# Sixteen attention steps: single transposes behind score pairs, a new order of bias kinds, one value burst per key tile

## The chip, the cores and the metric

The kernel runs on one core of a Trainium2 chip. The metric is device time in microseconds (us) of one execution, as the median of several. The engines are named as in the profile: PE is TensorE (its weight loads are shown apart as PEld), DVE is VectorE, ACT is ScalarE, POOL is GpSimd, SP is SyncE, which here only starts DMAs.

## What is computed

A two-layer model on x of shape (2, 512, 128). The part that this change touches is the first layer's attention: the same input goes through four attentions of 16 heads of 8 columns each. Two of them are full 512 x 512 attentions ("grid", with a bias of minus the distance, and "sem", without one), two are local and are done elsewhere on POOL.

```
gb, rb, eb, sb = _biases(s)                      # gb = -|i - j|, sb = 0
scores = einsum('bqhd,bkhd->bhqk', q, k) / sqrt(dh) + bias
a = softmax(scores, axis=-1)
o = einsum('bhqk,bkhd->bqhd', a, v)              # then the fusion, an FFN and a linear attention
```

## The kernel before

The full attentions are 16 **steps** (STEPS): 2 kinds x 2 batches x 4 groups of 4 heads. A step works on one kind, one batch and one group. Its operands lie in slot `u = step % 4`. In the kernel before, the kind is the step's parity: even steps are **biased** (grid), odd steps are **plain** (sem). `load` on SP fills a slot, `spread_v` on POOL its values.

For each step PE makes the scores twice:

- `score` (L1112) makes scores with queries on the partitions, a **row** of 128 x 512 for each of 16 (query tile, head); a biased row gets two more small products (`score_diag`, L1121). DVE takes each row's maximum (`row_max`, L734). This runs two steps ahead: in step n PE makes the rows of step n+2. The rows go through three PSUM banks, so row r waits until DVE has finished row r-3 (L1109).
- POOL splits the 16 maxima of the step into three bf16 parts (`split`, L348 to L354), PE transposes them (`max_t`, L1183) into bank 7, ACT copies them out (`max_evac`, L479), and SP carries them into the operand (`max_rows`, L254).
- `score_t` (L1135) makes the scores again with keys on the partitions and the maximum already subtracted, one 128 x 512 tile for each of 4 key tiles x 4 heads (biased ones with `score_t_diag`, L1144). ACT takes the exponential of each (L555), through three PSUM banks of its own.
- `weighted` (L1159) multiplies values by exponentials: four heads side by side, each in 32 columns of the array, in f32, 256 queries at a time; two such **half bursts** per key tile. A 33rd column of ones gives the sums. All go into bank 6; ACT copies it out (`o_evac`, L546) one step later; PE transposes it back in four 128 x 128 pieces (`o_back`, L1172) into bank 7; DVE divides by the sums (`o_inv` L741 and `o_norm` L749).

The order of PE's program is written by hand in `step` (L1284). A **pair** (`score_pair`, L1254) is one row of step n+2 and one tile of step n (or of step n+1 in the last key tile), on different halves of the array's rows, so that they run at once. A step has 16 pairs, (key tile, j) from (0, 0) to (3, 3). A half burst of the key tile before stands behind pairs 1 and 3 of each key tile (behind 2 and 3 in key tile 1), `max_t` at the end of key tile 0, `o_back` behind pair (2, 0). Where a pair has a row of one kind and a tile of the other it is called **mixed** here; in the kernel before only the pairs of key tile 3 are mixed.

Waits that the steps below use: `max_t` waits for POOL's split and, since both use bank 7, for `o_norm` (L1179). `o_back` waits for `max_evac` and `o_evac`. DVE's loop over rows is `step_max` (L787): in step n it does row r of step n+2 in turn, with `o_inv(n)` behind row 10 and `o_norm(n)` behind row 11; at n = 4 it does two small operations and at n = 9 one reciprocal behind row 3 for the local attentions.

Of the kernel before, what the change touches and what calls it, by code (L numbers as in the profile page):

```python
# [11 lines left out]
P = 128  # L12
B, S, D = 2, 512, 128
# [4 lines left out]
G = 4  # L18
# [11 lines left out]
OUTS = 16 * 2 * 3  # L30
LOADS = 16 * 2 * 2
STEPS = 2 * B * NG
VW = 32
WARM = 15
WARM_S = 8
# [2 lines left out]
O_AT = (10, 11)  # L38
BULK = 112
HEADS = (1, 0, 3, 2)  # L40
LOC_SOFT = 4
WO_AT, FOLD_AT, MT_AT = 4, 6, 11
TOKENS = 2 * NT + NT // 2
# [9 lines left out]
def program(nc, x, pk_a, pk_b, pk_c, rows, cst_bf, stk_c, out):  # L53
    ctx = ExitStack()
    with ctx:
# [157 lines left out]
        def _(sp):  # L213
# [26 lines left out]
            def load(u, bg):  # L240

                for side in range(2):
                    src = qk_dram[u % 2][side].rearrange("n (p s) d j q -> n s (d j) p q", s=2)
                    for half in range(2):
                        sp.dma_start(stk[HALF * half:HALF * half + DATA, u, side, :, :], src[bg, half]) \
                            .then_inc(load_done[u], 16)
# [58 lines left out]
        def _(gp):  # L305
# [28 lines left out]
            def spread_v(n):  # L334

                u, bg = n % 4, n // 2
                gp.tensor_copy(vb[:, u, :, :, 0:DH].rearrange("p k h c -> p k h c"),
                               vc[:, u % 2, bg].rearrange("p k (h c) -> p k h c", h=G)).then_inc(v_done[u], 1)

            def split(step):  # L340

# [326 lines left out]
        def _(dve):  # L668
# [74 lines left out]
            def o_norm(n, ty, slot):  # L743

                t4d = bank(7).rearrange("p (q h c) -> p q h c", q=QT, c=VW)
                dve.wait_ge(sm["o_rec"], n + 1)
                dst = o_sb[:, ty, :, slot, :].rearrange("p q (h d) -> p q h d", d=DH)
                inv = orec[:, :].rearrange("p (q h) -> p q h", q=QT).unsqueeze(3).broadcast_to([P, QT, G, DH])
                dve.tensor_tensor(dst, t4d[:, :, :, 0:DH], inv, ALU.mult).then_inc(sm["o_norm"], 1)  # L749
# [37 lines left out]
            def step_max(n):  # L787
                ahead = n + 2 < STEPS
                for r in range(4 * G):
                    if ahead:  # L790
                        row_max(n + 2, r)
                    if r == 10:
                        o_inv(n)
                    if r == 11:
                        o_norm(n, (n + 1) % 2, (n + 1) // 2)
                    if n == LOC_SOFT and r == 3:
                        dve.wait_ge(sm["loc_scores"], 1)
                        link(dve.tensor_tensor(lsm[:, :, :], l5[:, 0:4:3, :], l5[:, 1:5:3, :], ALU.max))
                        dve.tensor_tensor(lsm[:, 0, :], lsm[:, 0, :], l5[:, 2, :], ALU.max).then_inc(sm["loc_max"], 1)
                    if n == LOC_SOFT + 5 and r == 3:  # L800
                        dve.wait_ge(sm["loc_sum"], 1)
                        dve.reciprocal(lsm[:, :, :], lsm[:, :, :]).then_inc(sm["loc_inv"], 1)
                    if n == STEPS - 2 and r in T_AT:
                        t = T_AT.index(r)
                        dve.wait_ge(sm["oT"], t + 1)
                        dve.tensor_copy(oT_sb[:, t], bank(t % 2).rearrange("p (i c) -> p i c", i=4)) \
                            .then_inc(sm["oT_sb"], 1)
# [152 lines left out]
            x1_pair(0)  # L960
            gate_logits(1)
            o_inv(STEPS)
            o_norm(STEPS, 1, B * NG)
            early_stats2(0)
            x1_pair(1)
            stats2(0)
# [39 lines left out]
        def _(pe):  # L1006
# [96 lines left out]
            def score(step, r):  # L1103

                u, half, q, pair = step % 4, r % 2, r // G, r % G // 2
                at = HALF * half
                dst = bank(s_bank(step, r))
                if step >= 2:
                    pe.wait_ge(sm["s_max"], 16 * step + r + 1 - (2 if 16 * (step - 2) + r < 2 else 3))  # L1109
                elif half == 0 and 16 * step + r >= 4:  # L1110
                    pe.wait_ge(sm["s_max"], 16 * step + r - 2)
                ins = pe.matmul(dst, stk[at:at + MROW, u, 1, pair, P * q:P * (q + 1)], stk[at:at + MROW, u, 0, pair, :],  # L1112
                                start=True, stop=u % 2 == 1)
                if u % 2 == 1:
                    ins.then_inc(sm["s_ready"], 1)

            def score_diag(step, r, f):

                half, q = r % 2, r // G
                if step % 2 == 0:  # L1120
                    ins = pe.matmul(bank(s_bank(step, r))[:, P * q:P * (q + 1)],  # L1121
                                    ident_h(half, f), diag_h(half, f),
                                    start=False, stop=f == 1)
                    if f == 1:
                        ins.then_inc(sm["s_ready"], 1)

            def score_t(step, kt, h):

                u, half, pair = step % 4, h % 2, h // 2
                at = HALF * half  # L1130
                pos = HEADS.index(h)
                tile = 16 * step + 4 * kt + pos
                if tile >= 3:
                    pe.wait_ge(sm["st_free"], tile - 2)
                ins = pe.matmul(bank(st_bank(step, kt, pos)), stk[at:at + MROW + PARTS, u, 0, pair, P * kt:P * (kt + 1)],  # L1135
                                stk[at:at + MROW + PARTS, u, 1, pair, :], start=True, stop=u % 2 == 1)
                if u % 2 == 1:
                    ins.then_inc(sm["st_ready"], 1)

            def score_t_diag(step, kt, h, f):  # L1140

                half = h % 2
                if step % 2 == 0:
                    ins = pe.matmul(bank(st_bank(step, kt, HEADS.index(h)))[:, P * kt:P * (kt + 1)],  # L1144
                                    ident_h(half, f), diag_h(half, f), start=False, stop=f == 1)
                    if f == 1:
                        ins.then_inc(sm["st_ready"], 1)

            def weighted(step, kt, half):

                u = step % 4
                if half == 0:
                    pe.wait_ge(sm["st_free"], 16 * step + 4 * kt + 4)
                    if kt == 0:
                        pe.wait_ge(v_done[u], step // 4 + 1)
                        pe.wait_ge(sm["o_evac"], step + 1)
                q = slice(S // 2 * half, S // 2 * (half + 1))
                for h in range(G):
                    ins = pe.matmul(bank(6)[VW * h:VW * (h + 1), q], vb[:, u, kt, h, :],  # L1159
                                    a_buf[:, (4 * step + kt) % A_BUFS, h, q], start=kt == 0 and half == 0, stop=kt == QT - 1 and half == 1)  # L1160
                if half == 1:
                    ins.then_inc(sm["a_free"], 1)

            def o_back(n):

                if n + 1 < STEPS:
                    pe.wait_ge(sm["mt_evac"], n + 2)
                else:
                    pe.wait_ge(sm["o_norm"], n)
                pe.wait_ge(sm["o_evac"], n + 1)  # L1170
                for q in range(QT):
                    ins = pe.transpose(bank(7)[:, P * q:P * (q + 1)], oev[:, P * q:P * (q + 1)], ident)  # L1172
                ins.then_inc(sm["ot_ready"], 1)

            def max_t(step):

# [97 lines left out]
                elif n == STEPS - 1 and r in O_AT:  # L1274
                    out_product(O_AT.index(r))

            def weighted_behind(n, kt, half):

                if kt > 0:
                    weighted(n, kt - 1, half)  # L1280
                elif n > 0:
                    weighted(n - 1, QT - 1, half)

            def step(n):  # L1284

                for kt in range(QT):
                    if kt == 0 and n + 2 < STEPS:
                        pe.wait_ge(load_done[(n + 2) % 4], LOADS * ((n + 2) // 4 + 1))
                    score_pair(n, kt, 0)
                    if kt == 2:  # L1290
                        o_back(n)
                    score_pair(n, kt, 1)
                    if kt == 1:
                        score_pair(n, kt, 2)
                    weighted_behind(n, kt, 0)
                    if kt != 1:
                        score_pair(n, kt, 2)
                    score_pair(n, kt, 3)
                    weighted_behind(n, kt, 1)
                    if kt == 0 and n + 1 < STEPS:  # L1300
                        max_t(n + 1)

            for n in range(STEPS):
                step(n)
            for half in range(2):
                weighted(STEPS - 1, QT - 1, half)


            def h_products(b, f):
# [144 lines left out]
def _constants():  # L1454
# [14 lines left out]
        qside[3 * t + 1] = tile == t  # L1469
        qside[3 * t + 2] = (tile == t) * at  # L1470
    stk_c = np.zeros((CROWS, 4, 2, G // 2, S), np.float32)
    for u in (0, 2):
        stk_c[:BIAS, u, 0] = kside[:, None, :]
        stk_c[:BIAS, u, 1] = qside[:, None, :]
    stk_c[BIAS:BIAS + PARTS, :, 0] = 1.0
# [52 lines left out]
```

## Time and profile before

| what | value |
|---|---|
| time, median of 3 runs | 301.3 us (299.95 to 304.47) |
| the profiled execution: time, and span of its instructions | 302.2 us, 300.0 us |
| PE busy | 280.4 us (93%) |
| DVE busy | 235.5 us (79%) |
| ACT busy | 195.7 us (65%) |
| POOL busy | 96.3 us (32%) |
| granted TensorE clock, mean | 0.993 |

The span is from the first to the last instruction of the execution. Busy time is the union of an engine's instructions; matmuls overlap each other, so a busy PE can still be waiting inside. Behind a row of the timeline stands in brackets how long the engine was idle before it and what ended that. The rows below give starts in us from the span's start.

### The profile page before, as it was taken

The page shows a single profiled execution, that of the slowest core. Times are in us where ns is not written, and L with a number is a line of the kernel's source. Part 1 is how long each engine was busy: PE and PEld are TensorE (multiplying, and loading weights), DVE is VectorE, ACT ScalarE, POOL GpSimd, SP SyncE. Part 2 cuts the span into 40 slices and gives each one's busy share as a digit, 9 for nine tenths or more (in the row PEclk, how much of TensorE's full clock was granted, in tenths as well). Part 3 has the DMA queues.
Part 4 walks back from the last instruction along what each step waited for, and adds up shares of the span by engine and source line. Part 5 has one row for each costly group of instructions (what it writes and reads, how often), then busy time and mean ns, then how long its engine had stood idle before and what let it go on. Part 6 is the DMA issues. An engine that isn't in the chain of part 4 may idle for free.

```text
span 300.0 us, 7011 instructions
## 1 busy us (share of the span) xinstructions
PE 280.4 (93%) x2733; PEld 147.3 (49%) x2733; DVE 235.5 (79%) x527; ACT 195.7 (65%) x375; POOL 96.3 (32%) x148
## 2 busy tenths in 40 slices
PE   8789998979999999999989999999999799999765
PEld 4456754533433443433433433434526666676754
DVE  3766697879999999899899899897303879767873
ACT  1585344868888888898896898898694321224430
POOL 4134111019678120132642863446300010313120
PEclk9999999999999999999999999999999999999997
DMA  7996964912101101101110201200000000000002
GB/s 244 221 298 190 359 208 128 260 40 57 55 2 56 57 8 50 56 27 30 56 47 10 56 23 37 56 0 3 4 0 2 0 0 3 0 1 2 0 0 70
DMA packets 17948, 20.39 MB, mean 68 GB/s; under 512 B 1943, under 2 KB 16859, under 8 KB 17503
## 3 DMA queue, kind: packets, MB, share of 16 engines
q1 hardware_dynamic: 17916, 19.96, 22.2%
q8 instruction: 21, 0.34, 0.5%
q14 instruction: 11, 0.08, 0.1%
HBM read 10.84 MB, written 6.82 MB: 59 GB/s over the span
## 4 chain that ended last, share of the span: by engine, by line
PE 72%; DVE 11%; ACT 8%; SPq 4%; issue 2%; DMA 2%; POOLq 0%; POOL 0%; ACTq 0%; DVEq 0%
PE ps L1159 21%; PE ps L1112 15%; PE ps L1135 6%; PE ps L1063 5%; ACT parts L555 4%; PE ps L1172 3%; PE ps L1121 3%; SPq L269 3%; PE ps L1315 2%; PE ps L1144 2%; PE ps L1250 2%; PE ps L1070 2%; PE ps L1012 2%; DMA stk<-mrow 2%; PE ps L1046 2%
## 5 line engine op out<-in xcount | busy, mean ns | idle before, releaser
L734 DVE TENSOR_REDUCE mneg<-ps 128x1 f32<-128x512 f32 x256 | 159.8, 679 | 19.7 <-PE ps L1121 17.0
L555 ACT ACTIVATE parts<-ps 128x512 f32<-128x512 f32 x256 | 137.5, 592 | 27.6 <-PE ps L1144 15.0
L1135 PE MATMUL ps<-stk 63*128 63x512 bf16 x256 | 87.3, 384 | 1.2 <-ACT kv L535 0.7
L1112 PE MATMUL ps<-stk 60*128 60x512 bf16 x256 | 83.8, 383 | 3.5 <-DMA stk<-mrow 1.6
L1159 PE MATMUL ps<-parts,vb 128*32 128x256 f32 x1024 | 81.0, 391 | 0.2 <-ACT oev L546 0.2
L1112 PEld LDWEIGHTS ps<-stk 60*128 60x128 bf16 x256 | 21.1, 93 | 57.5 <-issue 27.2
L1144 PE MATMUL ps<-cb 64*128 64x128 bf16 x256 | 33.4, 215 | 0.0
L348 POOL CAST mprt<-mneg 128x16 bf16<-128x16 f32 x16 | 3.4, 213 | 92.6 <-DVE mneg L734 69.2
L1121 PE MATMUL ps<-cb 64*128 64x128 bf16 x256 | 32.1, 215 | 0.0
L1159 PEld LDWEIGHTS ps<-parts,vb 128*32 128x32 f32 x1024 | 20.6, 108 | 21.8 <-issue 9.9
L1135 PEld LDWEIGHTS ps<-stk 63*128 63x128 bf16 x256 | 22.4, 93 | 9.0 <-ACT parts L555 4.9
L1144 PEld LDWEIGHTS ps<-cb 64*128 64x128 bf16 x256 | 23.0, 95 | 7.6
L1121 PEld LDWEIGHTS ps<-cb 64*128 64x128 bf16 x256 | 21.5, 95 | 9.1
L312 POOL TENSOR_SCALAR rstd<-mv 128x4 f32<-128x4 f32 x8 | 1.8, 231 | 63.4 <-DVE mv L848 58.0
L1063 PE MATMUL ps<-wb,nx 128*128 128x256 f32 x64 | 17.2, 398 | 0.0
L1315 PE MATMUL ps<-kv,wc 128*128 128x512 f32 x32 | 14.8, 599 | 0.0
L1063 PEld LDWEIGHTS ps<-wb,nx 128*128 128x128 f32 x64 | 11.2, 189 | 3.2 <-issue 1.4
L1070 PE MATMUL ps<-cb 128*128 128x256 bf16 x78 | 11.1, 295 | 0.7 <-ACT kv L630 0.7
L370 POOL TENSOR_TENSOR prod<-kv,ql 128x1024 f32<-128x1024 f32 x5 | 11.7, 2364 | 0.0
L546 ACT ACTIVATE oev<-ps 128x512 f32<-128x512 f32 x17 | 10.4, 610 | 1.2 <-PE ps L1159 1.2
L590 ACT ACTIVATE kv<-ps 128x512 f32<-128x512 f32 x8 | 4.8, 595 | 9.2 <-PE ps L1315 9.2
L1172 PE MATMUL ps<-pa,oev 128*128 128x128 f32 x64 | 10.5, 286 | 0.0
(162 smaller groups left out, 369.8 us busy)
## 6 DMA issues: line engine op xcount, KB each, us to landing
kv<-kv SPq DMA_DIRECT2D x2, 896.0 KB
stk<-qk_gk SPq DMA_DIRECT2D x16, 96.0 KB, 2.3
stk<-qk_gq SPq DMA_DIRECT2D x16, 96.0 KB, 2.3
stk<-qk_sk SPq DMA_DIRECT2D x16, 96.0 KB, 2.2
stk<-qk_sq SPq DMA_DIRECT2D x16, 96.0 KB, 2.3
stk<-mrow SPq DMA_DIRECT2D x64, 3.0 KB
wc<-pk_c SPq DMA_DIRECT2D x1, 1024.0 KB, 6.3
qk_gk<-parts SPq DMA_DIRECT2D x2, 384.0 KB, 3.7
```

What stands on the lines that cost most here:

```text
L370: ins = gp.tensor_tensor(pv[:, n], kv[:, n, 0], ql[:, 0 if n < 3 else 1], ALU.mult)
L555: act.activation(a_buf[:, (4 * n + kt) % A_BUFS, h, :], bank(st_bank(n, kt, pos)), ACT.Exp) \
L734: dve.tensor_reduce(mneg[:, step % 2, r:r + 1], bank(s_bank(step, r)), AX.X, ALU.max, negate=True) \
L1063: ins = pe.matmul(dst[:, 256 * half:256 * (half + 1)], side[:, t // QT, P * (t % QT):P * (t % QT + 1)], wb[:, c:c + 256], start=True, stop ...
L1070: pe.matmul(bank(bk)[:, 0:2 * P], ident_b, cb[:, 0:2 * P], start=True, stop=True)
L1112: ins = pe.matmul(dst, stk[at:at + MROW, u, 1, pair, P * q:P * (q + 1)], stk[at:at + MROW, u, 0, pair, :], start=True, stop=u % 2 == 1)
L1121: ins = pe.matmul(bank(s_bank(step, r))[:, P * q:P * (q + 1)], ident_h(half, f), diag_h(half, f), start=False, stop=f == 1)
L1135: ins = pe.matmul(bank(st_bank(step, kt, pos)), stk[at:at + MROW + PARTS, u, 0, pair, P * kt:P * (kt + 1)], stk[at:at + MROW + PARTS, u, 1 ...
L1144: ins = pe.matmul(bank(st_bank(step, kt, HEADS.index(h)))[:, P * kt:P * (kt + 1)], ident_h(half, f), diag_h(half, f), start=False, stop=f ...
L1159: ins = pe.matmul(bank(6)[VW * h:VW * (h + 1), q], vb[:, u, kt, h, :], a_buf[:, (4 * step + kt) % A_BUFS, h, q], start=kt == 0 and half == ...
L1172: ins = pe.transpose(bank(7)[:, P * q:P * (q + 1)], oev[:, P * q:P * (q + 1)], ident)
L1315: pe.matmul(bank(2 + 2 * (n % 2) + k), wc[:, w + P * f:w + P * (f + 1)], nT[:, b, :], start=True, stop=True).then_inc(sm["h_mm"], 1)
```

## The change

Four edits, all in the 16 steps:

1. `KIND = (0, 1, 1, 0)`: the kind is that of slot u, biased, plain, plain, biased, and no longer the step's parity. Step n and step n+2 are now always of different kinds, so in key tiles 0 to 2 every pair is mixed.
2. `weighted` is one burst of 512 columns per key tile, behind pair 1 (behind pair 2 in key tile 1). The second place, behind pair 3, is empty.
3. `o_back` is four single transposes, one behind each of pairs (2, 1), (2, 3), (3, 1) and (3, 3). The last step keeps all four behind (2, 0).
4. `o_inv` and `o_norm` of step n move to step n+1, behind rows 0 and 1.

```
+KIND = (0, 1, 1, 0)
+BACK_AT = ((2, 1), (2, 3), (3, 1), (3, 3))
...
                     if ahead:
                         row_max(n + 2, r)
-                    if r == 10:
+                    if n >= 1 and r == 0:
+                        o_inv(n - 1)
+                    if n >= 1 and r == 1:
+                        o_norm(n - 1, KIND[(n - 2) % 4], n // 2)
+                    if n + 1 == STEPS and r == 10:
                         o_inv(n)
...
-            def weighted(step, kt, half):
+            def weighted(step, kt):
...
                 for h in range(G):
-                    ins = pe.matmul(bank(6)[VW * h:VW * (h + 1), q], vb[:, u, kt, h, :],
-                                    a_buf[:, (4 * step + kt) % A_BUFS, h, q], start=kt == 0 and half == 0, stop=kt == QT - 1 and half == 1)
+                    ins = pe.matmul(bank(6)[VW * h:VW * (h + 1), :], vb[:, u, kt, h, :],
+                                    a_buf[:, (4 * step + kt) % A_BUFS, h, :], start=kt == 0, stop=kt == QT - 1)
+                ins.then_inc(sm["a_free"], 1)
...
+            def o_back(n, q):
+
+                if q == 0:
+                    if n + 1 < STEPS:
+                        pe.wait_ge(sm["mt_evac"], n + 2)
+                    else:
+                        pe.wait_ge(sm["o_norm"], n)
+                    pe.wait_ge(sm["o_evac"], n + 1)
+                ins = pe.transpose(bank(7)[:, P * q:P * (q + 1)], oev[:, P * q:P * (q + 1)], ident)
+                if q == QT - 1:
+                    ins.then_inc(sm["ot_ready"], 1)
...
+            def pair_and_back(n, kt, j):
+
+                score_pair(n, kt, j)
+                if n + 1 < STEPS and (kt, j) in BACK_AT:
+                    o_back(n, BACK_AT.index((kt, j)))
...
-                    score_pair(n, kt, 0)
-                    if kt == 2:
-                        o_back(n)
-                    score_pair(n, kt, 1)
+                    pair_and_back(n, kt, 0)
+                    if kt == 2 and n + 1 == STEPS:
+                        for q in range(QT):
+                            o_back(n, q)
+                    pair_and_back(n, kt, 1)
                     if kt == 1:
-                        score_pair(n, kt, 2)
-                    weighted_behind(n, kt, 0)
+                        pair_and_back(n, kt, 2)
+                    weighted_behind(n, kt)
                     if kt != 1:
-                        score_pair(n, kt, 2)
-                    score_pair(n, kt, 3)
-                    weighted_behind(n, kt, 1)
+                        pair_and_back(n, kt, 2)
+                    pair_and_back(n, kt, 3)
```

The order of PE's instructions shows two places. First key tile 2 of a step. Before, in a plain step, from pair (2, 0): a row (L1112) and a tile (L1135), the four transposes together (L1172), and half bursts (L1159, 32 x 256) behind pairs 1 and 3.

```order
L1112 MATMUL ps<-stk 128x512
L1135 MATMUL ps<-stk 128x512
L1172 MATMUL ps<-pa,oev 128x128 x4
L1112 MATMUL ps<-stk 128x512
L1135 MATMUL ps<-stk 128x512
L1159 MATMUL ps<-parts,vb 32x256 x4
L1112 MATMUL ps<-stk 128x512
L1135 MATMUL ps<-stk 128x512
L1112 MATMUL ps<-stk 128x512
L1135 MATMUL ps<-stk 128x512
L1159 MATMUL ps<-parts,vb 32x256 x4
```

After, from pair (2, 1) of a step with biased tiles and plain rows (lines are renumbered: L1118 row, L1141 tile, L1150 the tile's small products, L1175 transpose, L1163 burst):

```order
L1118 MATMUL ps<-stk 128x512
L1141 MATMUL ps<-stk 128x512
L1150 MATMUL ps<-cb 128x128 x2
L1175 MATMUL ps<-pa,oev 128x128
L1163 MATMUL ps<-parts,vb 32x512 x4
L1118 MATMUL ps<-stk 128x512
L1141 MATMUL ps<-stk 128x512
L1150 MATMUL ps<-cb 128x128 x2
L1118 MATMUL ps<-stk 128x512
L1141 MATMUL ps<-stk 128x512
L1150 MATMUL ps<-cb 128x128 x2
L1175 MATMUL ps<-pa,oev 128x128
```

One transpose now stands right ahead of the burst, the next one alone between two pairs; key tile 3 repeats this.

Second, the end of key tile 0, around `max_t` (L1183). Before, in a plain step, from the half burst behind pair (0, 1):

```order
L1159 MATMUL ps<-parts,vb 32x256 x4
L1112 MATMUL ps<-stk 128x512
L1135 MATMUL ps<-stk 128x512
L1112 MATMUL ps<-stk 128x512
L1135 MATMUL ps<-stk 128x512
L1159 MATMUL ps<-parts,vb 32x256 x4
L1183 MATMUL ps<-cb,mprt 12x128 x4
L1112 MATMUL ps<-stk 128x512
L1135 MATMUL ps<-stk 128x512
```

After, from the burst behind pair (0, 1) (`max_t` is L1187):

```order
L1163 MATMUL ps<-parts,vb 32x512 x4
L1118 MATMUL ps<-stk 128x512
L1141 MATMUL ps<-stk 128x512
L1150 MATMUL ps<-cb 128x128 x2
L1118 MATMUL ps<-stk 128x512
L1141 MATMUL ps<-stk 128x512
L1150 MATMUL ps<-cb 128x128 x2
L1187 MATMUL ps<-cb,mprt 12x128 x4
L1118 MATMUL ps<-stk 128x512
L1141 MATMUL ps<-stk 128x512
L1150 MATMUL ps<-cb 128x128 x2
```

`max_t` stood behind a half burst and now stands alone between two pairs.

## Rows read from the trace of the kernel before

**Rows 1.** The page's chain that ended last, shares of the span by engine.
```profile
PE 72%; DVE 11%; ACT 8%; SPq 4%; issue 2%; DMA 2%; POOLq 0%; POOL 0%; ACTq 0%; DVEq 0%
```

**Rows 2.** Windows from one `o_back` to the next: length, busy time (instructions) per engine, clock, DMA.
```profile
81.64:92.35 10.71, 10.62 (x125) 4.24 (x126) 10.03 (x18) 9.33 (x18) 8.93 (x9) 1.00 0.14 40
92.35:103.49 11.14, 11.14 (x149) 4.92 (x150) 10.69 (x21) 9.56 (x19) 5.43 (x8) 1.00 0.14 39
...
147.18:159.16 11.98, 10.64 (x125) 4.19 (x126) 11.30 (x19) 9.55 (x18) 6.07 (x8) 1.00 0.12 35
```

**Rows 3.** PE's timeline, key tile 2 of a biased step: start, length, line, operation.
```profile
81.14 0.39 PE L1112 MATMUL ps<-stk 60*128 60x512 bf16 x1
...
82.16 0.39 PE L1112 MATMUL ps<-stk 60*128 60x512 bf16 x1
...
82.59 0.64 PE L1159 MATMUL ps<-parts,vb 128*32 128x256 f32 x8
83.16 0.39 PE L1112 MATMUL ps<-stk 60*128 60x512 bf16 x1
...
83.51 0.38 PE L1112 MATMUL ps<-stk 60*128 60x512 bf16 x1
...
84.50 0.39 PE L1112 MATMUL ps<-stk 60*128 60x512 bf16 x1
```

**Rows 4.** PE's timeline, half bursts behind two mixed and then two plain pairs.
```profile
85.15 0.64 PE L1159 MATMUL ps<-parts,vb 128*32 128x256 f32 x8
...
86.38 0.64 PE L1159 MATMUL ps<-parts,vb 128*32 128x256 f32 x8
...
87.49 0.64 PE L1159 MATMUL ps<-parts,vb 128*32 128x256 f32 x8
```

**Rows 5.** PE's timeline, `out_t`: four f32 transposes, then a half burst.
```profile
212.85 0.33 PE L1236 MATMUL ps<-pa,o_sb 128*128 128x128 f32 x1
...
213.23 0.27 PE L1236 MATMUL ps<-pa,o_sb 128*128 128x128 f32 x1
213.43 0.64 PE L1159 MATMUL ps<-parts,vb 128*32 128x256 f32 x8
```

**Rows 6.** PE's timeline, five half bursts back to back at the end.
```profile
229.50 2.37 PE L1159 MATMUL ps<-parts,vb 128*32 128x256 f32 x40
```

**Rows 7.** PE's timeline, a half burst, `max_t` and the next pair.
```profile
99.53 0.64 PE L1159 MATMUL ps<-parts,vb 128*32 128x256 f32 x8
99.99 0.39 PE L1183 MATMUL ps<-cb,mprt 128*12 128x128 bf16 x4
100.31 0.39 PE L1112 MATMUL ps<-stk 60*128 60x512 bf16 x1
```

**Rows 8.** DVE's timeline: row maxima, `o_inv`, `o_norm`, and the local attentions' operations.
```profile
84.31 0.25 DVE L741 RECIPROCAL orec<-ps 128x16 f32<-128x16 f32 x1
84.47 0.63 DVE L734 TENSOR_REDUCE mneg<-ps 128x1 f32<-128x512 f32 x1
...
85.21 7.86 DVE L734 TENSOR_REDUCE mneg<-ps 128x1 f32<-128x512 f32 x13
...
94.18 0.69 DVE L734 TENSOR_REDUCE mneg<-ps 128x1 f32<-128x512 f32 x1 [0.20 <-PE ps L1112]
...
100.51 0.42 DVE L798 TENSOR_TENSOR lsm<-ls 128x256 f32<-128x256 f32 x1
...
155.53 1.74 DVE L802 RECIPROCAL lsm<-lsm 128x256 f32<-128x256 f32 x1
```

**Rows 9.** PE's timeline in a plain step: two rows of scores from key tile 1 on.
```profile
89.66 0.86 PE L1112 MATMUL ps<-stk 60*128 60x512 bf16 x2
90.14 0.39 PE L1135 MATMUL ps<-stk 63*128 63x512 bf16 x1
...
93.76 0.39 PE L1112 MATMUL ps<-stk 60*128 60x512 bf16 x1
```

**Rows 10.** POOL's timeline, the last of the split's four instructions.
```profile
99.10 0.23 POOL L354 TENSOR_TENSOR mprt<-mres,mprt 128x16 bf16<-128x16 f32 x1
```

More of the change, by code:

```diff
@@ L242, in load @@
                 for side in range(2):
-                    src = qk_dram[u % 2][side].rearrange("n (p s) d j q -> n s (d j) p q", s=2)
+                    src = qk_dram[KIND[u]][side].rearrange("n (p s) d j q -> n s (d j) p q", s=2)
                     for half in range(2):
@@ L337, in spread_v @@
                 gp.tensor_copy(vb[:, u, :, :, 0:DH].rearrange("p k h c -> p k h c"),
-                               vc[:, u % 2, bg].rearrange("p k (h c) -> p k h c", h=G)).then_inc(v_done[u], 1)
+                               vc[:, KIND[u], bg].rearrange("p k (h c) -> p k h c", h=G)).then_inc(v_done[u], 1)
             def split(step):
@@ L791, in step_max @@
                         row_max(n + 2, r)
-                    if r == 10:
+                    if n >= 1 and r == 0:
[3 more added lines that the diff above has]
+                    if n + 1 == STEPS and r == 10:
                         o_inv(n)
-                    if r == 11:
-                        o_norm(n, (n + 1) % 2, (n + 1) // 2)
+                    if n + 1 == STEPS and r == 11:
+                        o_norm(n, KIND[(n - 1) % 4], (n + 1) // 2)
                     if n == LOC_SOFT and r == 3:
@@ L962, in _ @@
             o_inv(STEPS)
-            o_norm(STEPS, 1, B * NG)
+            o_norm(STEPS, KIND[(STEPS - 1) % 4], B * NG)
             early_stats2(0)
@@ L1112, in score @@
                 ins = pe.matmul(dst, stk[at:at + MROW, u, 1, pair, P * q:P * (q + 1)], stk[at:at + MROW, u, 0, pair, :],
-                                start=True, stop=u % 2 == 1)
-                if u % 2 == 1:
+                                start=True, stop=KIND[u] == 1)
+                if KIND[u] == 1:
                     ins.then_inc(sm["s_ready"], 1)
@@ L1119, in score_diag @@
                 half, q = r % 2, r // G
-                if step % 2 == 0:
+                if KIND[step % 4] == 0:
                     ins = pe.matmul(bank(s_bank(step, r))[:, P * q:P * (q + 1)],
@@ L1135, in score_t @@
                 ins = pe.matmul(bank(st_bank(step, kt, pos)), stk[at:at + MROW + PARTS, u, 0, pair, P * kt:P * (kt + 1)],
-                                stk[at:at + MROW + PARTS, u, 1, pair, :], start=True, stop=u % 2 == 1)
-                if u % 2 == 1:
+                                stk[at:at + MROW + PARTS, u, 1, pair, :], start=True, stop=KIND[u] == 1)
+                if KIND[u] == 1:
                     ins.then_inc(sm["st_ready"], 1)
@@ L1142, in score_t_diag @@
                 half = h % 2
-                if step % 2 == 0:
+                if KIND[step % 4] == 0:
                     ins = pe.matmul(bank(st_bank(step, kt, HEADS.index(h)))[:, P * kt:P * (kt + 1)],
@@ L1147, in score_t_diag @@
                         ins.then_inc(sm["st_ready"], 1)
-            def weighted(step, kt, half):
+            def weighted(step, kt):
                 u = step % 4
[L1152 to L1157, printed above, removed]
-                for h in range(G):
-                    ins = pe.matmul(bank(6)[VW * h:VW * (h + 1), q], vb[:, u, kt, h, :],
-                                    a_buf[:, (4 * step + kt) % A_BUFS, h, q], start=kt == 0 and half == 0, stop=kt == QT - 1 and half == 1)
[L1161 to L1173, printed above, removed]
+                pe.wait_ge(sm["st_free"], 16 * step + 4 * kt + 4)
+                if kt == 0:
+                    pe.wait_ge(v_done[u], step // 4 + 1)
+                    pe.wait_ge(sm["o_evac"], step + 1)
+                for h in range(G):
+                    ins = pe.matmul(bank(6)[VW * h:VW * (h + 1), :], vb[:, u, kt, h, :],
[11 more added lines that the diff above has]
+                    ins.then_inc(sm["ot_ready"], 1)
             def max_t(step):
@@ L1275, in score_pair, with weighted_behind @@
                     out_product(O_AT.index(r))
-            def weighted_behind(n, kt, half):
+            def weighted_behind(n, kt):
                 if kt > 0:
-                    weighted(n, kt - 1, half)
+                    weighted(n, kt - 1)
                 elif n > 0:
-                    weighted(n - 1, QT - 1, half)
+                    weighted(n - 1, QT - 1)
+            def pair_and_back(n, kt, j):
+                score_pair(n, kt, j)
+                if n + 1 < STEPS and (kt, j) in BACK_AT:
+                    o_back(n, BACK_AT.index((kt, j)))
             def step(n):
@@ L1304, in _ @@
                 step(n)
-            for half in range(2):
-                weighted(STEPS - 1, QT - 1, half)
+            weighted(STEPS - 1, QT - 1)
             def h_products(b, f):
@@ L1471, in _constants @@
     stk_c = np.zeros((CROWS, 4, 2, G // 2, S), np.float32)
-    for u in (0, 2):
+    for u in (0, 3):
         stk_c[:BIAS, u, 0] = kside[:, None, :]
```

## The prediction

> **What bounds the kernel now.** I read the chain of waits first: PE holds 72% of it, DVE 11%, ACT 8% [rows 1]. Then windows from one `o_back` to the next. Two steps, one around each kind, take 10.71 + 11.14 = 21.85 us, so 10.93 per step, and PE is busy in 10.62 and 11.14 of it, DVE in 10.03 and 10.69, ACT in 9.33 and 9.56 [rows 2]. PE sets the pace, but DVE is only some 5% behind it. So two things must be worked out: PE's own work per step, and how often it has to wait for DVE's row maxima.
>
> PE's own work comes from starts in its timeline. Two pairs and a half burst take 1.34 us with biased pairs (83.16 to 84.50 [rows 3]), 1.23 with mixed and 1.11 with plain ones (85.15 to 86.38 to 87.49 [rows 4]). Two biased pairs in a row start 0.35 apart (83.16, 83.51 [rows 3]). So a half burst put between two pairs costs 1.00 - 0.35 = 0.65 (82.16 to 83.16), and `o_back` 1.02 - 0.35 = 0.67 (81.14 to 82.16 [rows 3]). A group of two pairs is worth 0.69 biased, 0.57 mixed, 0.45 plain.
>
> **The bursts (edit 2): -0.9 us of PE per step.** Five half bursts back to back are ten passes of four matmuls in 2.37 us; without the last one's 0.40 that is 0.22 per pass [rows 6]. A half burst is two passes, 0.44, so 0.21 of its 0.65 goes into entering and leaving. A burst of 512 columns streams twice as long: 0.88 + 0.21 = 1.09. Four of them for eight halves: 4.36 for 5.2, -0.84; with 0.66 for a half burst, which the rounding of the rows allows, -0.92. I take -0.9. Bounds: -0.5, if entering and leaving costs a long burst half as much again (0.1 x 4 less), and -1.3, if leaving it were free (0.1 x 4 more).
>
> **The transposes (edit 3): +0.5.** Four f32 transposes start 0.38 apart from first to last [rows 5]: 0.16 behind the first, which waits for its own load, then 0.11 each. One alone between two pairs costs what four do without three followers: 0.67 - 0.33 = 0.34. That holds behind (2, 3) and (3, 3). Behind (2, 1) and (3, 1) a burst follows. There rows have a half burst 0.20 behind the start of the last transpose [rows 5], 0.09 more than the next transpose would be. So 0.05 + 0.11 + 0.09 = 0.25 on top of the burst. Sum 2 x 0.34 + 2 x 0.25 = 1.18 for 0.67: +0.5. Bounds: 0.11 each next to a burst, nothing for the switch (+0.2), or 0.34 each (+0.7).
>
> Here a rule is weighed. `max_t` follows a half burst at 99.99, 0.46 behind its start, that is, as soon as both passes have streamed: no switch is seen there, while the 0.20 above has one. The Trainium skill, TensorEngine Tiling (Array Packing), section Key Properties, says that a change of tiling mode, not of the tile alone, drains TensorE. The row behind the transposes agrees; that of `max_t`, which changes mode as well if 12 columns count as the full width, does not. By the rule at both places `max_t` would lose 0.09 less by its move and the sum would be 1.2 us lower; I go by the rows.
>
> **`max_t` moves away from a burst (edit 2 again): +0.2.** Before, a half burst with `max_t` takes 0.78 up to the next pair (99.53 to 100.31 [rows 7]) instead of 0.57 (82.59 to 83.16 [rows 3]): 0.21. Now it stands between two pairs: 0.32 from its start to the next pair [rows 7] and 0.09 to enter, 0.41.
>
> **Kinds (edit 1): +0.1.** Groups of two mixed pairs lie midway between the others, so sorting them anew gains nothing by itself: the same small products are made. Key tile 1 makes groups of three pairs twice a step, and a mixed pair without a partner takes 0.34 and not 0.28: about +0.1. What the order of kinds does is to make all steps alike.
>
> PE's own work so falls by 0.9 - 0.5 - 0.2 - 0.1 = 0.1 us per step, and no more.
>
> **Waits for DVE: +0.3.** Row r of the scores waits for the maximum of row r-3. In a plain step this is seen before: DVE works without a gap, thirteen maxima from 85.21 in 7.86, 0.598 apart [rows 8]; the eighth, row 3, starts at 89.40, and PE's row 6 comes 0.74 later, at 90.14, when a plain pair's 0.23 behind row 5 at 89.66 would have been 89.89 [rows 9]. Such waits are 0.45 of the 21.85 by my count, 0.22 per step.
>
> Afterwards they come in each step, and for this reason: `o_inv` and `o_norm` (edit 4) now stand behind rows 0 and 1, between the bursts of key tiles 3 and 0. They add (84.47 - 84.31) + (85.21 - 84.47 - 0.598) = 0.30 to DVE's rows [rows 8]. Take row 14, the first behind the long burst of key tile 3: DVE is idle there. From PE's start of a plain row to DVE's start is 0.42 (93.76 [rows 9], 94.18 [rows 8]), for a biased row its small products' 0.12 more, on average 0.48. Then five rows to row 3: 5 x 0.598 + 0.30 = 3.29; then 0.74 until PE's row 6. Sum 4.51. PE's own way from row 14 to row 6 is 0.57 (pairs), 0.34 (transpose), 0.57, 1.09 (burst), 0.57, 0.41 (`max_t`), 0.57: 4.12. So PE waits 0.4 in key tile 1 of each step, plus about 0.1 in smaller ones, for 0.22 before. Bounds: nothing (row 3 is done in time), or one row of DVE more, 0.6. `max_t` also waits for `o_norm`, on the same chain: it is done some 0.1 behind PE's arrival, and this time is part of the 0.4. Behind `max_t` are queued all pairs of key tile 1, so DVE's and ACT's next inputs; the row wait swallows them. POOL's split ends 0.66 ahead of `max_t` now (99.10 + 0.23 [rows 10], 99.99 [rows 7]) and keeps 0.2 of it by the same schedule.
>
> Sum per step: -0.1 + 0.5 - 0.22, about +0.17. It holds for the thirteen steps from key tile 3 of step 0 on: **+2.2**.
>
> **The local attentions' work on DVE: +0.6.** At n = 4 it is hidden before: DVE has slack in the biased step (11.14, as elsewhere [rows 2]). Its two operations, the first of 0.42 at 100.51 [rows 8] and a smaller one, now fall between row 3 and rows 4 to 6, for which pair (2, 1) waits: +0.4. The reciprocal, 1.74 at 155.53 [rows 8], cost 11.98 - 10.71 = 1.27 [rows 2] and will cost 1.4 to 1.5.
>
> **The last two steps: -0.8.** They have no rows, so no waits for DVE. Bursts give -0.9 each; step 14 pays `max_t` and dearer neighbours of its transposes; biased tiles move from step 14 to step 15. ACT's exponentials limit part of it. Bounds 0 and -1.6.
>
> Nothing else is on the path: loads into the slots start earlier (`a_free` comes after one burst now), and POOL, SP's DMAs and ACT have the slack that the windows show.
>
> Total +2.2 + 0.6 - 0.8 = +2.0 on the profiled execution's 302.2. Against the median of 301.3, which I take as the base: **303.3 us**.
>
> **The rivals.**
>
> *PE's time alone (faster).* If DVE is early enough at row 3, all waits vanish: -0.1 - 0.22 = -0.32 per step, -4.2, and -0.8 at the end: 296.3. If the transposes beside a burst cost 0.11 and not 0.25 besides, it is another 3.6: 292.7. For it: DVE's own work is only 16 x 0.598 + 0.30 = 9.9 of 10.9. Against it: the chain above needs no full DVE, only six rows in a stretch where PE has one burst.
>
> *The divide holds `max_t` (slower).* `o_norm` now stands ahead of `max_t`, with one row between it and `o_inv`. If DVE enters the step one row later than I have it, `max_t` and row 6 come 0.6 later in each step: +7.8 more, 311. It decides from 0.3 per step on, 4 us in all. For it: my margin there is negative already. Against it: DVE idles ahead of row 14 in each step by my schedule and so starts each chain afresh.
>
> *No effect of the kinds.* If the pace is PE's in both orders, equal steps bring nothing; that is part of the forecast.
>
> **How the numbers follow.** The forecast (waits eat the gain, 299 to 307) gets 0.70, PE's time alone 0.17, the divide 0.13. A measurement of this kernel tells about 2%, 6 us, from no change. Of the faster rival three quarters lie below 295.3, of the slower one all but a little above 307.3: faster 0.13, within 2% 0.75, slower 0.12. The range 297 to 308 takes in the bounds of the wait in part and leaves out 2 in 10.
>
> **What would show it.** In the changed profile: a burst of 512 columns takes 1.09 from its start, less entry, to the next pair; single transposes 0.34 and 0.25; steps of equal length, 11.1 us each; PE waiting for DVE's maxima at the third pair of key tile 1 in each step, 0.4 us; DVE idle ahead of rows 10 and 14. I am wrong if steps are under 10.7 us (no such wait, or cheap transposes) or over 11.4 (the divide holds PE).

## The result, and the profile after

The changed kernel takes 306.44 us (median of four, 305.73 to 306.65), the kernel before 301.27 beside it. The ratio is 1.0146 with a 95% interval of 1.0094 to 1.0198: within 2%, and on the slower side. The profiled execution after took 306.56 us with a span of 304.5, against 302.2 and 300.0 before. So 4.5 us are to be found.

Windows cut at the same four points of both programs find them: `max_t` of steps 1, 2 and 15, and DVE's first operation on the gate's logits. First the kernel before (length, busy time and instructions of PE, its weight loads, DVE, ACT, POOL, then clock and DMA):

```profile
54.28:67.21 12.93, 11.32 (x147) 4.92 (x146) 10.54 (x19) 9.79 (x21) 0.87 (x4) 1.00 0.48 142
67.21:210.06 142.85, 141.03 (x1752) 58.90 (x1748) 132.63 (x235) 123.38 (x237) 69.44 (x99) 1.00 0.13 36
210.06:229.61 19.55, 19.25 (x180) 9.20 (x179) 3.78 (x9) 14.68 (x29) 2.21 (x3) 1.00 0.01 2
229.61:299.90 70.29, 59.75 (x402) 44.76 (x400) 51.54 (x180) 20.05 (x37) 10.15 (x14) 0.97 0.03 8
```

The same windows of the changed kernel:

```profile
55.00:69.38 14.38, 12.85 (x98) 4.54 (x97) 10.16 (x19) 9.27 (x19) 1.40 (x6) 0.81 0.41 121
69.38:216.41 147.03, 144.32 (x1343) 57.02 (x1341) 132.96 (x235) 118.71 (x236) 68.06 (x97) 1.00 0.12 35
216.41:236.18 19.77, 19.34 (x152) 8.99 (x156) 3.87 (x8) 14.84 (x29) 2.29 (x3) 1.00 0.01 2
236.18:304.40 68.22, 57.89 (x378) 42.90 (x377) 51.53 (x180) 20.05 (x37) 10.15 (x14) 1.00 0.03 8
```

| stretch | before | after | difference | forecast |
|---|---|---|---|---|
| up to `max_t` of step 2 | 67.21 | 69.38 | +2.2 | 0 |
| thirteen steps | 142.85 | 147.03 | +4.2 | +2.8 |
| last two steps | 19.55 | 19.77 | +0.2 | -0.8 |
| the rest | 70.3 | 68.2 | -2.1 | 0 |

The first and the last line go with the granted clock: 0.81 in the first window after and 1.00 before, 1.00 in the last one after and 0.97 before. They nearly cancel here. The whole bursts are not what costs in the first line: the kernel e2 below, which has them and the new kinds, takes 12.74 between the same two points (54.86, 67.60). About 0.4 of that line lies ahead of the first `max_t` in the trace (43.84 and 44.25), at a clock of 1.00 in both, and is not explained. What the change itself does stands in the thirteen steps. One of them now takes 11.20 us, for 10.92 (four without the local attentions' work, from `max_t` to `max_t`, after, 44.81/4):

```profile
114.50:159.31 44.81, 44.37 (x416) 17.68 (x417) 40.63 (x73) 36.87 (x74) 12.96 (x28) 1.00 0.13 38
```

and before, 43.69/4:

```profile
110.96:154.65 43.69, 43.51 (x548) 18.29 (x544) 40.68 (x73) 38.30 (x74) 13.27 (x27) 1.00 0.14 39
```

The page of the changed kernel shows where to look: in the chain that ended last DVE has 26%, for 11% in [rows 1], and 42.0 us of the idle time ahead of a score's weight load are put down to row maxima, for 25.3 before (the last two rows, after and before: busy, mean ns, then idle time before it and its releasers). Such idle time runs beside PE's products, so it shows the place and not the loss:

```profile
PE 59%; DVE 26%; SPq 4%; issue 4%; ACT 3%; DMA 2%; POOL 0%; POOLq 0%; DVEq 0%; ACTq 0%
...
L1118 PEld LDWEIGHTS ps<-stk 60*128 60x128 bf16 x256 | 20.4, 94 | 65.0 <-DVE mneg L736 42.0
...
L1112 PEld LDWEIGHTS ps<-stk 60*128 60x128 bf16 x256 | 21.1, 93 | 57.5 <-issue 27.2 <-DVE mneg L734 25.3 <-DMA stk<-mrow 2.1
```

PE's timeline of one changed step (start, length, line; L1118 is a row of scores, L1175 a transpose, L1163 a burst, L1187 `max_t`):

```profile
115.05 0.38 PE L1118 MATMUL ps<-stk 60*128 60x512 bf16 x1
...
115.63 0.39 PE L1118 MATMUL ps<-stk 60*128 60x512 bf16 x1
...
119.30 0.39 PE L1118 MATMUL ps<-stk 60*128 60x512 bf16 x1
...
119.95 0.33 PE L1175 MATMUL ps<-pa,oev 128*128 128x128 f32 x1
120.21 0.39 PE L1118 MATMUL ps<-stk 60*128 60x512 bf16 x1
...
120.58 0.39 PE L1118 MATMUL ps<-stk 60*128 60x512 bf16 x1
...
121.01 0.33 PE L1175 MATMUL ps<-pa,oev 128*128 128x128 f32 x1
121.27 1.07 PE L1163 MATMUL ps<-parts,vb 128*32 128x512 f32 x8
122.27 0.39 PE L1118 MATMUL ps<-stk 60*128 60x512 bf16 x1
...
125.74 0.38 PE L1187 MATMUL ps<-cb,mprt 128*12 128x128 bf16 x4
126.05 0.39 PE L1118 MATMUL ps<-stk 60*128 60x512 bf16 x1
```

A burst takes 1.00 from its start to the next pair, a transpose 0.26 (with the prediction's 0.09 to enter, 1.09 and 0.35), a transpose ahead of a burst 0.26, `max_t` 0.31. The third pair of key tile 1 starts 0.58 behind the second (115.05, 115.63); the prediction has 0.34 for such a pair, so it is about 0.24 late. DVE in the same step:

```profile
117.59 1.89 DVE L736 TENSOR_REDUCE mneg<-ps 128x1 f32<-128x512 f32 x3 [0.23 <-PE ps L1127]
119.83 2.48 DVE L736 TENSOR_REDUCE mneg<-ps 128x1 f32<-128x512 f32 x4 [0.35 <-PE ps L1127]
122.81 1.89 DVE L736 TENSOR_REDUCE mneg<-ps 128x1 f32<-128x512 f32 x3 [0.49 <-PE ps L1127]
...
125.32 0.27 DVE L751 TENSOR_TENSOR o_sb<-ps,orec 128x128 f32<-128x128 f32 x1
```

DVE runs dry ahead of rows 7, 10 and 14, 1.07 us per step, and each of these rows is the first behind a burst. Both engines wait, at different places of one step.

### The profile page after: what moved, and what is told of

Same layout as the page of the kernel before. It is cut to its first block, busy times and chain, and to the rows that moved or that the text cites. A ratio compares the mean times of both kernels' runs of the same rounds, so it can differ in the third digit from the quotient of the medians.

```text
span 304.5 us, 5987 instructions
## 1 busy us (share of the span) xinstructions
PE 284.1 (93%) x2221; PEld 142.9 (47%) x2221; DVE 236.1 (78%) x527; ACT 191.0 (63%) x375; POOL 95.5 (31%) x148
## 4 chain that ended last, share of the span: by engine, by line
PE 59%; DVE 26%; SPq 4%; issue 4%; ACT 3%; DMA 2%; POOL 0%; POOLq 0%; DVEq 0%; ACTq 0%
PE ps L1163 14%; DVE mneg L736 14%; PE ps L1118 12%; PE ps L1069 5%; PE ps L1175 4%; PE ps L1141 4%; SPq L271 3%; PE ps L1324 2%; DVE x_sb L845 2%; PE ps L1018 2%; PE ps L1127 2%; DMA stk<-mrow 2%; PE ps L1150 2%; PE ps L1052 2%; PE ps L1335 2%
## 5 line engine op out<-in xcount | busy, mean ns | idle before, releaser
L557 ACT ACTIVATE parts<-ps 128x512 f32<-128x512 f32 x256 | 132.7, 589 | 38.5 <-PE ps L1141 19.4
L1141 PE MATMUL ps<-stk 63*128 63x512 bf16 x256 | 87.0, 390 | 1.5 <-ACT parts L557 0.8
L1118 PE MATMUL ps<-stk 60*128 60x512 bf16 x256 | 84.4, 390 | 3.7 <-DMA stk<-mrow 1.5
L1163 PE MATMUL ps<-parts,vb 128*32 128x512 f32 x512 | 68.9, 611 | 0.1
L1118 PEld LDWEIGHTS ps<-stk 60*128 60x128 bf16 x256 | 20.4, 94 | 65.0 <-DVE mneg L736 42.0
L1150 PE MATMUL ps<-cb 64*128 64x128 bf16 x256 | 33.0, 219 | 0.0
L1127 PE MATMUL ps<-cb 64*128 64x128 bf16 x256 | 31.2, 215 | 0.0
L1150 PEld LDWEIGHTS ps<-cb 64*128 64x128 bf16 x256 | 21.2, 97 | 12.0 <-issue 1.0
L1141 PEld LDWEIGHTS ps<-stk 63*128 63x128 bf16 x256 | 21.3, 93 | 11.3 <-ACT parts L557 6.5
L1127 PEld LDWEIGHTS ps<-cb 64*128 64x128 bf16 x256 | 20.0, 95 | 11.0 <-issue 0.2
L1175 PE MATMUL ps<-pa,oev 128*128 128x128 f32 x64 | 20.4, 326 | 0.0
L1163 PEld LDWEIGHTS ps<-parts,vb 128*32 128x32 f32 x512 | 10.2, 108 | 8.1 <-issue 1.4
L1175 PEld LDWEIGHTS ps<-pa,oev 128*128 128x128 f32 x64 | 8.8, 140 | 8.6 <-issue 3.2
```

Source lines behind the costliest of these rows:

```text
L557: act.activation(a_buf[:, (4 * n + kt) % A_BUFS, h, :], bank(st_bank(n, kt, pos)), ACT.Exp) \
L1163: ins = pe.matmul(bank(6)[VW * h:VW * (h + 1), :], vb[:, u, kt, h, :], a_buf[:, (4 * step + kt) % A_BUFS, h, :], start=kt == 0, stop=kt == ...
```

## The experiments

I held three theories. **A**: a burst keeps PE away from scores for so long that DVE runs dry, and PE pays for it later; where the burst stands does not matter. **B**: single transposes and the lone `max_t` cost PE more than was thought, and DVE only follows. **C** came after the first runs: scores have three PSUM banks and tiles three, so a fourth pair of products in a row must wait until DVE and ACT are done with the first. Half bursts, the transposes and `max_t` cut the sixteen pairs of a step into groups of one to three. Four whole bursts with all else as before leave two groups of four, behind the bursts of key tiles 2 and 3.

**One edit alone.** The burst of 512 columns alone (`weighted` without `half`, behind pair 1, in key tile 1 behind pair 2):

```diff
-                    weighted_behind(n, kt, 0)
+                    weighted_behind(n, kt)
...
-                    weighted_behind(n, kt, 1)
```

> The kernel before with the burst of 512 columns alone: four transposes together behind the first pair of key tile 2, divide behind rows 10 and 11, old kinds. Theory A (a step is one chain that goes to and fro between PE and DVE: DVE runs out of rows when PE stays away from scores for longer than DVE's two rows in hand, and PE then waits for DVE a few rows later): PE's own work falls by 0.9 - 0.2 (max_t alone) - 0.1 = 0.6 us per step, but DVE is starved behind bursts, so steps of 10.6 to 10.8 for 10.93, about 298 us. Theory B (the changed kernel is slower because single transposes and the lone max_t cost PE more, DVE only follows): the whole 0.6 comes through, steps of 10.3, 293 us.

306.52 us for 301.53, ratio 1.0180 [1.0148, 1.0212], and 11.21 per step:

```profile
115.02:159.87 44.85, 43.28 (x418) 15.80 (x416) 40.87 (x73) 37.14 (x74) 12.97 (x28) 1.00 0.13 37
```

So the edit that was to pay for the others makes the kernel slower by itself. Neither number of A or B holds. PE's timeline of it, from one burst to the next:

```profile
119.20 1.06 PE L1159 MATMUL ps<-parts,vb 128*32 128x512 f32 x8
120.20 0.39 PE L1114 MATMUL ps<-stk 60*128 60x512 bf16 x1
...
120.43 0.59 PE L1114 MATMUL ps<-stk 60*128 60x512 bf16 x2
...
121.37 0.39 PE L1114 MATMUL ps<-stk 60*128 60x512 bf16 x1 [0.23 <-DVE mneg L736]
...
121.80 1.06 PE L1159 MATMUL ps<-parts,vb 128*32 128x512 f32 x8
```

and DVE beside it:

```profile
118.09 1.91 DVE L736 TENSOR_REDUCE mneg<-ps 128x1 f32<-128x512 f32 x3
120.62 0.69 DVE L736 TENSOR_REDUCE mneg<-ps 128x1 f32<-128x512 f32 x1 [0.62 <-PE ps L1114]
```

DVE has done its three rows at 120.00 and waits 0.62. Three pairs start within half a microsecond of 120.20. The fourth, at 121.37, follows the end of the first one's maximum (120.62 + 0.69 = 121.31) by 0.06. From the first pair of the four to the fourth pass 1.17 us, although DVE was idle and took the first row at once.

The order of kinds alone, and edits 3 and 4 alone (one transpose behind each of four pairs, the late divide, half bursts kept), one execution each:

```diff
-KIND = (0, 1, 0, 1)
+KIND = (0, 1, 1, 0)
```

> The kernel before with the order of kinds alone (biased, plain, plain, biased). Prediction: kinds cost 0.1 per step and make all steps alike: 11.0 for 10.92. By the two kernels with the burst that differ in the kinds alone (11.21 and 11.37): 11.1.

```diff
+BACK_AT = ((2, 1), (2, 3), (3, 1), (3, 3))
...
-                    if r == 10:
-                        o_inv(n)
+                    if n >= 1 and r == 0:
+                        o_inv(n - 1)
```

> The kernel before with edits 3 and 4 alone: single transposes, the late divide; half bursts and old kinds. All four transposes now stand next to a half burst, so the prediction's price is 4 x 0.25 - 0.67 = +0.33 us of PE per step; max_t stays behind a half burst. Waits for DVE: with the late divide on the chain from row 14 to row 3, the prediction has 0.3 more. Sum of both 11.5; PE's price alone 11.25; no effect 10.92.

Kinds alone: the four steps take 44.14 us, 11.04 each, 0.11 more than before, as predicted. Edits 3 and 4 alone: 45.03, 11.26 each, 0.33 more, which is PE's price for four transposes next to half bursts (11.25 expected). That leaves nothing for the late divide next to half bursts; it was not run by itself.

**One edit undone.** From the changed kernel: the transposes together again and the divide early (e2), half bursts again (e3), old kinds again (e4); each is the edit's part of the diff turned back.

> The changed kernel with edits 3 and 4 undone: four transposes together behind the first pair of key tile 2 and the divide behind rows 10 and 11 of the same step; new kinds and the 512-column burst stay. Both theories: as the burst alone within 1 us, if the order of kinds has no effect of its own. Against the changed kernel (steps of 11.23): theory A 10.6 to 10.8, as the divide leaves the chain behind the burst of key tile 3 and no transpose lengthens a burst; theory B 10.7, which is the 0.5 that single transposes cost PE.

> The changed kernel with edit 2 undone: two half bursts per key tile at the places of before; single transposes, the late divide and the new kinds stay. PE's own work rises by 0.9 - 0.2 - 0.1 = 0.6 us per step. Theory A: PE is never away from scores for longer than 0.25 + 0.65 = 0.9 us, less than DVE's two rows in hand (1.2), so DVE is not starved and most of the 0.7 us of waits per step goes: steps of 11.1 to 11.3, about as the changed kernel, 305 to 307 us. Theory B: steps of 11.8, 313 us.

> The changed kernel with the order of kinds undone alone (biased, plain, biased, plain). Both theories: the same products are made, so 306 us within 1; steps are no longer alike, but two of them take 22.4 to 22.6 together. If equal steps are what keeps the waits small, 309 us.

| kernel | ratio [95%] | us per step |
|---|---|---|
| e2, transposes together | 1.0214 [1.0174, 1.0254] | 45.44/4 = 11.36 |
| e3, half bursts | 1.0225 [1.0192, 1.0259] | 45.30/4 = 11.33 |
| e4, old kinds | 1.0183 [1.0142, 1.0224] | 44.84/4 = 11.21 |

The three (edit 2; edits 3 and 4; edit 1) cost 0.29, 0.33 and 0.11 alone, 0.73 in sum, and 0.28 together: they overlap. With the whole burst in place single transposes and the late divide gain 0.16 (e2 against the changed kernel), though by their prices the transposes cost PE 0.5: two of the four stand in the middle of a four, in time that would be waited. The trace of e2, whose fours have no transpose in them, shows it:

```profile
118.44 0.39 PE L1114 MATMUL ps<-stk 60*128 60x512 bf16 x1
...
119.73 0.39 PE L1114 MATMUL ps<-stk 60*128 60x512 bf16 x1 [0.23 <-DVE mneg L736]
```

From the first pair of a four to the fourth pass 1.29 us here and 1.28 in the changed kernel with a transpose between (119.30, 120.58). And in the changed kernel too the fourth pair follows the first one's maximum by 0.06: that maximum starts at 119.83, and with 0.69, as a single one takes in the rows of the burst alone, it ends at 120.52. What remains of edit 3 are the two transposes ahead of bursts, 2 x 0.26 for the 0.67 of four together, 0.15 less: about what was measured.

So B is wrong for the changed kernel: with whole bursts the transposes are not what costs. But no single edit is the cause either. Whole bursts alone and single transposes alone each cost about 0.3, and undoing either in the changed kernel makes it slower still (11.33 and 11.36). Both theories had e2 at 10.6 to 10.8 and were far off. For e3 A was nearer (11.1 to 11.3, B 11.8), and e4 came as both expected.

**DVE made fast.** Each maximum reads half of its row, so half of the scores are left out of it, and the exponentials are scaled by 0.01 to stay finite. This was done in the kernel before, the changed one and the one with the burst alone, one execution each (the maximum's line):

```diff
-dve.tensor_reduce(mneg[:, step % 2, r:r + 1], bank(s_bank(step, r)), ...
+dve.tensor_reduce(mneg[:, step % 2, r:r + 1], bank(s_bank(step, r))[:, 0:S // 2], ...
```

> The changed kernel with DVE made fast: each row maximum reads 256 of its 512 columns (half of the scores is left out of the maximum, and the exponentials are scaled by 0.01 so that they stay finite), all else as it was. What is left is the step that PE, with ACT, would make alone. Theory A (waits for DVE): the step falls from 11.23 by the 0.7 of waits that PE's timeline shows, to about 10.5. Theory B (single transposes and the burst cost PE itself): it stays at 11.0 or above.

> The kernel before with the same halved row maxima (half of the scores left out of the maximum, exponentials scaled by 0.01). PE's own step before: by the prediction's count of waits 10.93 - 0.22 = 10.7; by both theories 10.6 to 10.8.

> The kernel before with the 512-column burst alone, whose steps take 11.21, and the same halved row maxima (half of the scores left out of the maximum, exponentials scaled by 0.01). Theory A: the burst does save PE 0.6 us per step, and DVE's starvation alone hid it, so 10.1 for the 10.7 of the kernel before with halved maxima. Theory B (the long burst costs PE more than its passes, or ACT waits behind it): no faster than that one, 10.7 or more.

The four steps before, with halved maxima, 10.86 each (10.6 to 10.8 expected):

```profile
110.20:153.63 43.43, 43.35 (x548) 17.96 (x544) 25.80 (x73) 38.18 (x75) 13.24 (x27) 1.00 0.13 39
```

The changed kernel, 11.05:

```profile
113.10:157.31 44.21, 43.79 (x420) 17.91 (x417) 25.17 (x73) 36.74 (x74) 13.27 (x28) 1.00 0.14 38
```

The burst alone, 10.94:

```profile
111.45:155.20 43.75, 43.12 (x418) 16.41 (x417) 25.01 (x73) 37.07 (x74) 13.23 (x28) 1.00 0.13 38
```

DVE's busy time falls by 15 us in four steps, and the steps by 0.06, 0.15 and 0.27 each. A's 10.5 and 10.1 were wrong: with a DVE that is idle 40% of the time the burst still saves nothing. B's numbers (11.0 or above, 10.7 or more) came true; for the burst alone the trace shows the reason that it named second, ACT, next in line. The kernel with the burst alone and halved maxima, PE from a burst's end on (L1114 rows, L1137 tiles):

```profile
119.16 0.60 PE L1137 MATMUL ps<-stk 63*128 63x512 bf16 x2
...
119.72 0.38 PE L1137 MATMUL ps<-stk 63*128 63x512 bf16 x1
...
120.06 0.39 PE L1114 MATMUL ps<-stk 60*128 60x512 bf16 x1
120.35 0.39 PE L1137 MATMUL ps<-stk 63*128 63x512 bf16 x1
```

and ACT beside it:

```profile
119.70 1.09 ACT L557 ACTIVATE parts<-ps 128x512 f32<-128x512 f32 x2 [0.56 <-PE ps L1146]
```

The fourth tile starts 0.29 behind its row of scores (120.06, 120.35), when ACT, dry for 0.56, has done the first of its two exponentials (about 119.70 + 1.09/2 = 120.25). This is one place of many, but it led to C: the fourth of a row waits for whichever engine empties the first one's bank.

**The same instructions, two bursts moved by one pair.** The test of C against A. From the kernel with the burst alone:

```diff
+BURST_AT = (0, 2, 2, 1)
...
-                    weighted_behind(n, kt)
+                        if j == BURST_AT[kt]:
+                            weighted_behind(n, kt)
```

The bursts stood behind pairs 1, 2, 1 and 1 of key tiles 0 to 3 and now stand behind pairs 0, 2, 2 and 1. Bursts, the four transposes and `max_t` now leave groups of three or two pairs.

> The kernel before with the burst alone (steps of 11.21), the same instructions, two bursts moved by one pair: behind the first pair of key tile 0 and behind the third of key tile 2, so that no more than three pairs of products stand in a row without a burst, the transposes or max_t between them. Theory C (scores have three banks and tiles three, so the fourth pair in a row waits until DVE and ACT are done with the first; the long burst itself is no loss): steps of 10.5 to 10.8, 295 to 299 us, faster than before. Theory A (the 1.09 us away from scores starves DVE and ACT wherever the burst stands): steps of 11.1 to 11.3, 305 to 307.

301.57 us, ratio 1.0003 [0.9967, 1.0039], and 43.27/4 = 10.82 per step, for 306.52 us and 11.21 with the bursts one pair off. DVE idles 2.2 us in four steps instead of 4.0:

```profile
110.07:153.34 43.27, 41.89 (x417) 15.57 (x417) 41.05 (x73) 37.34 (x75) 12.98 (x28) 1.00 0.13 39
```

A three between two bursts, with no wait in it (PE, L1115 rows, L1160 bursts):

```profile
114.53 1.07 PE L1160 MATMUL ps<-parts,vb 128*32 128x512 f32 x8
115.53 0.39 PE L1115 MATMUL ps<-stk 60*128 60x512 bf16 x1
...
115.76 0.38 PE L1115 MATMUL ps<-stk 60*128 60x512 bf16 x1
...
116.09 0.38 PE L1115 MATMUL ps<-stk 60*128 60x512 bf16 x1
116.40 1.06 PE L1160 MATMUL ps<-parts,vb 128*32 128x512 f32 x8
```

A falls: with the same instructions the place of the bursts decides. C's numbers were too bold (10.5 to 10.8, and faster than before). DVE is now busy in 95% of the time, other threes still wait, and the last two steps take 20.41 us for 19.55, so the total only returns to that of before. One thing this run does not part: moving the bursts did away with the fours and also with the one pair that stood alone between the transposes and a burst. That the fourth pair of a four starts 0.06 behind the first one's maximum speaks for the fours.

**Whole bursts where they make no fours.** The kernel before, with whole bursts in key tiles 1 and 2 behind the third pair, half bursts elsewhere:

```diff
+WHOLE = (0, 1)
+BURST_AT = ((1, 3), (2,), (2,), (1, 3))
...
+                whole = kt in WHOLE
-                q = slice(S // 2 * half, S // 2 * (half + 1))
+                q = slice(0, S) if whole else slice(S // 2 * half, S // 2 * (half + 1))
```

> The kernel before with a burst of 512 columns in key tiles 1 and 2 alone, each behind the third pair, and half bursts as before in key tiles 3 and 0; again no more than three pairs in a row. PE is to save 2 x 0.2 us per step. Theory C: steps of 10.6 to 10.8 for 10.92, 297 to 300 us. Theory A: two of four long bursts cost half of what four do, 11.07, 303 to 304 us.

297.81 us, ratio 0.9879 [0.9836, 0.9923], and 42.62/4 = 10.66 per step:

```profile
109.12:151.74 42.62, 42.34 (x485) 17.14 (x480) 40.90 (x73) 37.54 (x74) 13.24 (x27) 1.00 0.13 40
```

It beats both kernels. The step is 0.27 shorter, of the 0.42 that two bursts' entries are worth by the prediction's price of 0.21, and DVE's idle time in it is 0.43, for 0.75 before. C named this time, A one of 303 to 304.

## Why the prediction was right, and where it was not

A change within 2% was forecast and came, and 306.4 us lies in the range. But it is 3 us above the forecast, and the reason given is only a part of the cause.

*Prices of PE's pieces: right.* 1.09 for a burst, 0.35 and 0.26 for a transpose, 0.31 for `max_t` (1.09, 0.34, 0.25, 0.32 predicted). Kinds cost 0.11. The 0.26 ahead of a burst agrees with the rule weighed there (the Trainium skill, TensorEngine Tiling (Array Packing), section Key Properties). No run parts a switch of mode from the burst's own weight loads.

*PE waits at the third pair of key tile 1, DVE idle ahead of rows 10 and 14: right* (0.24 late, 0.4 predicted; 0.35 and 0.49 idle). Steps without the reciprocal are alike, from 11.1 to 11.4. The divide does hold `max_t`: `o_norm` ends at 125.59, and `max_t` starts at 125.74, 0.53 behind its pair (125.21), where a transpose comes 0.43 behind one (119.52, 119.95). That is the 0.1 that I had put into the wait, not the rival's 0.6.

*Waits: the term that was mis-sized.* The sum had 11.1 per step, measured are 11.20. I followed one chain, rows 14 to 3, and gave the rest 0.1. But a burst leaves DVE dry at three places and not two (row 7 as well), and the fourth pair behind a burst waits for the first one's maximum: it starts 0.37 behind its neighbour (120.21, 120.58) for 0.28, twice a step.

*The reason behind the waits: too narrow.* I put them down to DVE's pace and to the divide in the chain. With maxima at half their length 0.15 of the step goes, and 0.19 over the kernel before stays. A whole burst takes away the spacing that half bursts gave: it costs 0.29 alone, where my terms of PE (-0.9, +0.2 and +0.1 for groups of three) would have given -0.6. My +0.5 for the transposes had a hole of the same kind: two of them fill time that is waited anyway. That the two errors nearly cancel, and the step came out at 11.20 for 11.1, is in part luck. The rival "PE's time alone" missed the three banks too: that DVE is fast enough does not make the wait vanish, as halved maxima showed.

*The local attentions: +0.6 in all, measured 0.3 to 0.4.* The step at n = 4 is 0.14 longer than its neighbours, not 0.4; the reciprocal's 1.4, as predicted.

*The last two steps: -0.8, measured +0.2.* There are no rows there, so I saw nothing that a burst could starve. By the trace ACT takes DVE's place; no run tests it. What the weight loads of tiles waited for from `max_t` of step 14 to the end of the steps, one step with rows included (total, times, longest), after:

```profile
PEld ps L1141 <- ACT parts L557: 5.9, 9, 0.8
```

and before:

```profile
PEld ps L1135 <- ACT parts L555: 4.3, 11, 0.4
```

*The first steps: not in the sum.* Most of 2.2 us of the profiled difference goes with a lower granted clock there, and the end gives 2.1 back in the same way. I had taken the clock as given in both.

## What to carry to other kernels

Work that sits between producers is not only a cost: half bursts paced sixteen pairs through three banks, and merging them took the pacing away along with 0.8 to 0.9 us of PE's work by the prices above. Before merging fillers, count how many producers then stand in a row and how many buffers they have; if the first is larger, the saving turns into a wait for whichever consumer empties the oldest buffer. Merge where the group stays within the buffers: two of four merges, placed so, gave 1.2%, all four in the obvious places cost 1.8%.

## What was not expected of the hardware

The granted clock of TensorE fell to the lower level (1.2 GHz, 0.50) in the first steps of some kernels and not of others, behind the same idle stretches. In the changed kernel PE stood idle for 0.69 and 0.44 us at 50.3 and 51.9 and for 1.53 us ahead of 62.92 (waiting for `mrow`), and these windows followed:

```profile
54.00:56.00 2.00, 2.00 (x16) 0.91 (x15) 1.74 (x3) 2.00 (x5) 0.00 (x0) 0.50 1.04 301
...
64.00:66.00 2.00, 2.00 (x12) 0.13 (x4) 0.63 (x2) 0.52 (x2) 0.00 (x0) 0.50 0.04 8
```

The kernel before has these gaps as well (0.69 and 0.44, and 1.57 us ahead of 62.66, also for `mrow`) and kept 1.00 behind all three:

```profile
54.00:56.00 2.00, 1.96 (x32) 1.05 (x32) 2.00 (x5) 2.00 (x5) 0.00 (x0) 1.00 0.99 295
```

It fell near its end instead, behind 2.73 us of idle PE; there the changed kernel stayed at 1.00:

```profile
290.00:299.90 9.90, 6.50 (x38) 5.22 (x38) 3.43 (x9) 1.41 (x2) 0.00 (x0) 0.78 0.19 53
```

By the windows of the result the price is up to 1.5 us in the first steps (14.38 for 12.93) and 2 at the end, where both kernels do the same work. That is as much as half of what the change does. What decides it was not tested.
